# First floor of each batch and value copies moved to ScalarE in an attention and expert layer

### Which function is being tuned?

```python
inner = -einsum(q_hyp[..., :1], k_hyp[..., :1]) + einsum(q_hyp[..., 1:], k_hyp[..., 1:])
mdot = maximum(-inner, 1.0 + 1e-06)                  # the "floor"
dist = arccosh(mdot)                                 # sqrt, sqrt, sum, log
scores_hyper = -(dist * dist) / curv_k               # square, scaled by head
scores = (1.0 - alpha) * scores_euclid + alpha * scores_hyper
attn = softmax(where(causal, scores, -inf)) * spike_mask
y = einsum('bhts,bhsd->bhtd', attn, v)
```

### What was edited?

The floor of chunk 0 of every batch leaves DVE. ScalarE computes `relu(score - M_MIN*HS*HS)` from PSUM, and the small constant that the relu drops comes back in the biases of the two roots (`edge`). The copies of the values into `vone` leave GpSimd for ScalarE. In ScalarE's step the floor of the next batch stands behind the log of chunk 3, ahead of the copy of the fifth maxima (`evac_max(s - 1, 4)`), and the copies of the values behind the log of chunk 1. TensorE issues the product of floor 0 ahead of `turn(b, bpar, 3)` instead of behind it. On DVE `normalise` moves behind the sixth maximum.

```diff
@@ TensorE @@
-                        pe.wait_ge(w_ok, at * NC_ + n + 1)
+                        if n == 0:
+                            pe.wait_ge(wa_ok, at + 1)
+                        else:
+                            pe.wait_ge(w_ok, at * (NC_ - 1) + n)
...
                     attend(b, bpar, 1)
+                    produce(s + 1, 1 - par, build, True, 0, free=(s, users[-2]))
                     turn(b, bpar, 3)
-                    produce(s + 1, 1 - par, build, True, 0, free=(s, users[-2]))
                     turn_max(b, bpar, 4)
@@ ScalarE @@
+            def values(b, par):
+                if b >= 2:
+                    act.wait_ge(pv_ok, (b - 1) * HALVES)
+                for t in range(TB):
+                    last = nc.scalar.activation(
+                        vone[:, par, t, :, 0:D],
+                        proj[:, b * TB + t, VI:VI + C].rearrange("p (h d) -> p h d", d=D), ACT.Copy)
+                last.then_inc(val_ok, 1)
...
+                        low, high = 0.0, 1.0
+                        if c == 0:
+                            act.wait_ge(wa_ok, s + 1)
+                            low, high = edge[:, 1:2], edge[:, 2:3]
...
                     log(s, par, c)
                     if has_two and c == 1:
                         feature_y(s - 2)
+                    if c == 1:
+                        values(s, par)
+                    if c == 3 and s + 1 < NB:
+                        floor(s + 1)
                     if has_prev and c < 4:
                         evac_max(s - 1, c + 1)
...
+            def floor(s):
+                act.wait_ge(m_ps, s * NC_ + 1)
+                if s > 0:
+                    act.wait_ge(zp_ok, (s - 1) * ZP + 1)
+                nc.scalar.activation(zb[:, 0, :], score[0][:, :], ACT.Relu, bias=edge[:, 0:1]).then_inc(wa_ok, 1)
@@ VectorE @@
-                    low(0)
                     low(1)
                     square(b, bpar, 0)
...
                     add_roots(s, par, 5)
+                    top(5)
                     if has_two:
                         normalise(s - 2)
-                    top(5)
                     return
```

More of the change, by code:

```diff
@@ L54, in sandwich @@
     NC_ = len(CHUNKS)
+    LEAST = (M_MIN - 1.0) * HS * HS
     HALVES = 2 * NC_
@@ L117, in sandwich @@
         sc1 = sb("sc1", [P, 4])
+        edge = sb("edge", [P, 3])
         mu = sb("mu", [P, NT])
@@ L274, in sandwich @@
         v_ok = sem("v_ok")
+        val_ok = sem("val_ok")
         opd_ok = sem("opd_ok")
@@ L277, in sandwich @@
         w_ok = sem("w_ok")
+        wa_ok = sem("wa_ok")
+        edge_ok = sem("edge_ok")
         s1_ok = sem("s1_ok")
@@ L392, in _ @@
                     turn_operands(i * 2 + par, par, EUC)
-            sp.wait_ge(v_ok, 2 * NB)
+            sp.wait_ge(v_ok, NB)
+            sp.wait_ge(val_ok, NB)
             sp.dma_start(wouts, wout).then_inc(wc_in, 16)
@@ L541, in factors @@
                                       acf[:, ds(b * TB, TB), :]).then_inc(v_ok, 1)
[L543 to L550, removed]
             MS = 4
@@ L589, in step @@
                     add_roots(s, par, 1)
-                    values(s, par, True)
                     pool.wait_ge(fac_ok, 2)
@@ L623, in step @@
                     vectors(s + 2)
-                if work:
-                    values(s, par, False)
             for b in range(2):
@@ L850, in attend @@
                     reuse(pe, yev_ok, b)
-                    pe.wait_ge(v_ok, 2 * b + 2)
+                    pe.wait_ge(val_ok, b + 1)
                 for j in range(2):
@@ L1196, in step @@
                             act.wait_ge(t_ps, (s - 2) * HALVES + 2 * c + 2)
-                        act.wait_ge(w_ok, s * NC_ + c + 1)
-                        nc.scalar.activation(za[:, par, c, :], zb[:, c, :], ACT.Sqrt,
+                        low, high = 0.0, 1.0
+                        if c == 0:
+                            act.wait_ge(wa_ok, s + 1)
+                            low, high = edge[:, 1:2], edge[:, 2:3]
+                        else:
+                            act.wait_ge(w_ok, s * (NC_ - 1) + c)
+                        nc.scalar.activation(za[:, par, c, :], zb[:, c, :], ACT.Sqrt, bias=low,
                                              scale=0.5 / (HS * HS)).then_inc(s1_ok, 1)
                         act.wait_ge(s1_ok, s * NC_ + c + 1)
-                        nc.scalar.activation(zb[:, c, :], zb[:, c, :], ACT.Sqrt, bias=1.0,
+                        nc.scalar.activation(zb[:, c, :], zb[:, c, :], ACT.Sqrt, bias=high,
                                              scale=0.5 / (HS * HS)).then_inc(s_ok, 1)
@@ L1235, in step @@
                     evac_max(s - 1, 5)
+            def floor(s):
[3 more added lines that the diff above has]
+                nc.scalar.activation(zb[:, 0, :], score[0][:, :], ACT.Relu, bias=edge[:, 0:1]).then_inc(wa_ok, 1)
             lengths_root(1)
             factors(1)
+            act.wait_ge(edge_ok, 3)
+            floor(0)
             act.wait_ge(xs_zero, 16)
+            act.wait_ge(const_ok, CONSTS)
             steps(act, step)
@@ L1435, in factors @@
                 dve.wait_ge(fac_ok, part + 1)
+            V.memset(edge[:, 0:1], -M_MIN * HS * HS).then_inc(edge_ok, 1)
+            V.memset(edge[:, 1:2], 0.5 * LEAST / (HS * HS)).then_inc(edge_ok, 1)
+            V.memset(edge[:, 2:3], 1.0 + 0.5 * LEAST / (HS * HS)).then_inc(edge_ok, 1)
             bias_x(0, 0)
@@ L1477, in square @@
                 dve.wait_ge(l_ok, b * NC_ + c + 1)
-                dve.wait_ge(v_ok, 2 * b + 1)
+                dve.wait_ge(v_ok, b + 1)
                 for h, col, width in heads_of(c):
@@ L1551, in step @@
                     if kind == "floor":
-                        floor(s, c, score[pos % 2], has_prev)
+                        if c > 0:
+                            floor(s, c, score[pos % 2], has_prev)
                     else:
```

### What does the profiler show before the change?

How to read it: one execution, slowest core, us unless ns; L and a number is a source line. 1 busy time by engine, 2 the same in 40 slices (tenths; PEclk the granted TensorE clock), 3 DMA queues, 4 the chain that set the end, 5 groups by cost and what they waited for, 6 DMA issues and landing times. The chain is left out here.

```text
span 954.4 us, 16686 instructions
## 1 busy us (share of the span) xinstructions
PE 625.5 (66%) x5210; PEld 503.4 (53%) x5210; DVE 746.0 (78%) x2356; ACT 585.0 (61%) x868; POOL 607.3 (64%) x1097
## 2 busy tenths in 40 slices
PE   2560148878887887888787887889907107676640
PEld 1230016656666765766675665667807006676640
DVE  5798798999999999999999899987565302655661
ACT  3551698798788789779778779864352002544340
POOL 3170467877787887787788687551271575778653
PEclk9785559999999999999998999989955557978985
DMA  8240011221311211211212121104000127344300
GB/s 261 72 89 0 0 22 24 41 28 23 46 23 23 46 23 24 46 23 26 43 34 27 31 36 33 24 6 110 2 0 1 65 105 257 96 129 142 116 19 13
DMA packets 88071, 50.79 MB, mean 53 GB/s; under 512 B 69404, under 2 KB 82079, under 8 KB 87985
## 3 DMA queue, kind: packets, MB, share of 16 engines
q1 hardware_dynamic: 81968, 32.82, 15.9%
q0 software_dynamic: 6016, 16.92, 5.3%
HBM read 21.12 MB, written 12.35 MB: 35 GB/s over the span
## 5 line engine op out<-in xcount | busy, mean ns | idle before, releaser
L1481 DVE SCALAR_TENSOR_TENSOR za<-za,acb 128x256 f32<-128x256 f32 (+1 forms) x512 | 200.7, 456 | 1.9 <-POOL acb L540 1.9
L1492 DVE CUSTOM_DVE_ANT_0 za<-score,za 128x256 f32<-128x256 f32 (+1 forms) x512 | 148.3, 352 | 3.0 <-DVE za L1481 1.3
L781 PE MATMUL score<-opd 32*128 32x256 f16 (+1 forms) x1024 | 79.4, 254 | 98.9 <-DVE zb L1459 94.5
L862 PE MATMUL yps<-pt,vone 128*72 128x128 f32 x1024 | 132.7, 286 | 0.0
L1459 DVE TENSOR_SCALAR zb<-score 128x1024 f32<-128x1024 f32 x96 | 113.6, 1216 | 16.4 <-PE score L781 16.3
L862 PEld LDWEIGHTS yps<-pt,vone 128*72 128x72 f32 x1024 | 120.5, 150 | 8.8 <-issue 4.9
L581 POOL TENSOR_TENSOR za<-za,zb 128x1024 f32<-128x1024 f32 x32 | 75.0, 2364 | 73.2 <-ACT zb L1201 42.1
L840 PE MATMUL tra<-ident,za 128*128 128x128 f32 x768 | 120.9, 282 | 0.0
L781 PEld LDWEIGHTS score<-opd 32*128 32x128 f16 x1024 | 30.4, 94 | 141.9 <-DVE zb L1459 119.8
L835 PE MATMUL tra<-mrow,pick 128*128 128x256 bf16 (+1 forms) x512 | 76.0, 253 | 42.0 <-ACT pt L1171 16.5
L1201 ACT ACTIVATE zb<-zb 128x1024 f32<-128x1024 f32 x96 | 101.5, 1057 | 3.0
(11 more groups left out here) (218 smaller groups left out, 1360.9 us busy)
## 6 DMA issues: line engine op xcount, KB each, us to landing
rows_d<-za SPq DMA_DIRECT2D x1, 5280.0 KB, 21.3
za<-rows_d SPq DMA_DIRECT2D x10, 528.0 KB, 3.8
za<-in_w,zb POOLq DMA_INDIRECT x40, 3.8
out_x<-zb,za POOLq DMA_INDIRECT x40, 2.3
xin<-in_x SPq DMA_DIRECT2D x1, 512.0 KB, 4.8
opd<-stk SPq DMA_TRANSPOSE x32, 4.4
rows_d<-big,zb POOLq DMA_INDIRECT x32, 2.4
big<-in_wo SPq DMA_DIRECT2D x1, 256.0 KB
```

The costliest lines, as they stand in the source:

```text
L781: last = nc.tensor.matmul(bank2[:, col:col + width], opd[32 * r:32 * r + 32, par, kind, 0, tt, g, :], opd[32 * r:32 * r + 32, par, kind, 1 ...
L862: last = nc.tensor.matmul(yps[0:YW, col:col + P], vflat[:, par, t, first:first + YW], weights_of(b, k)[:, n, :], start=(k == 0 and n == 0) ...
L1481: last = V.scalar_tensor_tensor(v, v, acb[:, par, tt * H + h:tt * H + h + 1], v, ALU.mult, ALU.mult)
L1492: last = V.tensor_tensor_reduce(out=v, in0=bank2[:, col:col + width], in1=v, scale=1.0, scalar=-3.0e38, op0=ALU.add, op1=ALU.max, accum_ou ...
```

### What were the times without the change?

| | before |
|---|---|
| median of 3 runs, us | 961.96 (956.49 to 964.39) |
| profiled execution, us | 956.25, span 954.4 |
| VectorE (DVE) busy, whole span | 746.0 us (78%) |
| ScalarE (ACT) busy | 585.0 us (61%) |
| GpSimd (POOL) busy | 607.3 us (64%) |
| TensorE (PE) busy | 625.5 us (66%) |
| 350 to 410 us of the span: DVE, PE, ACT, POOL busy | 59.44, 50.12, 49.77, 48.06 us of 60 |
| floor, L1459 on DVE | 96 times, 1216 ns each |
| root, L1201 on ACT | 96 times, 1057 ns each |

### What was predicted before the run?

It took VectorE as the bound (944 us if it alone counted), but floor 1's chain as cancelling the 18.3 us saving. Chain growth of at most 4.5 us and 2 to 3 us back were summed as about -2 us: 960 us, 948 to 969.

### Faster or slower?

The edit cost 2.0% of the run time.

| | before | after |
|---|---|---|
| median, us | 959.23 (4 runs) | 975.21 (4 runs, 971.86 to 977.22) |
| ratio to before | | 1.0198, 95% interval 1.0154 to 1.0241 |
| profiled execution, us | 956.25, span 954.4 | 977.22, span 975.4 |
| DVE, ACT, POOL, PE busy, us | 746.0, 585.0, 607.3, 625.5 | 720.6, 611.7, 597.0, 633.9 |
| mean period of a step, us | 34.71 | 36.22 |

The kernel became slower by 2%. The period is the distance between two table loads of ScalarE that open the log half of a step, the mean of the 12 periods from the load at about 207 us on. The 14 periods from the load at about 138 us on are 485.2 us together before and 505.8 after: 20.6 of the 21.0 us by which the span grew. VectorE did 25 us less, as the change intended. Ratios leave out runs more than 1.5% above the fastest run of the same kernel, which concerns the last experiment alone.

A forecast was written before the change was run, and what follows sets the result against it.

The forecast's parts named there:

- floor 1 is tied to a chain which VectorE's saving doesn't shorten: Chunk 1's floor waits for ScalarE's maxima copy and exponentials, then TensorE's transposes and product; 1.22 us saved becomes about as much idle.
- VectorE at 59.44 of 60 us busy (350 to 410 us): Sign that VectorE bounds the kernel where the change acts; with VectorE alone counting, the saving gives 944 us.
- The prediction's other case: Chain gives way a little, transposes come earlier, two thirds of 18.3 us gained: 949 us; chance 0.22 for over 1% faster.
- the floors' 18.3 us: On VectorE, one floor of 1.22 us a batch removed over the 15 steps that have a batch before them.
- ScalarE's floor falls into its wait: ScalarE's new floor, about 1.06 us, fits its 1.43 us wait for the turned fifth maxima.
- the chain grows by 0 to 0.3 us a step: The chain through ScalarE and TensorE to floor 1 perhaps lengthens by this much a step, at most 4.5 us in all.
- moving the copies of the values gives 2 to 3 us back: Copies leave GpSimd, where two took 0.70 us beside VectorE's squares; a tenth or two of a microsecond a step returns.
- The sum of "about -2 us": Net of all terms over the whole kernel, stated beside the forecast of 960 us.
- So the chain becomes no shorter, and perhaps 0 to 0.3 us a step longer: Conclusion from ScalarE's floor fitting its wait and TensorE's work before the turn of the maxima staying the same in sum.

The follow-up runs named there:

- the last experiment: Copies of the values alone moved to ScalarE, floor and orders as before, against the kernel before: median 964.34 us of 10 runs, ratio 1.0019 (0.9968 to 1.0069).

### Why was the prediction wrong?

**The main cause.** Relieved of a floor, VectorE frees the PSUM buffers earlier, and TensorE runs ahead of ScalarE. The change so made TensorE idle for about 2.5 us a step just ahead of the transposes of chunk 0, which ScalarE waits for, and there its granted clock fell to half (0.50). In nine of the 13 full steps from about 170 to 625 us this took in all of those transposes: 2.65 us up to the next turn of maxima instead of 1.42; in four of the nine it lasted long enough to slow the work behind as well. In the other four steps it began near their end (1.60 to 1.70 us) and took in the work behind, up to the third turn of maxima (5.6 to 5.7 instead of 4.3 us). The mean step grew from 34.71 to 36.22 us. With eight useless matmuls a step in that gap, and nothing else altered, the changed kernel took 952.85 instead of 975.21 us, against 955.13 for the kernel before. So all of the loss, and somewhat more, is the clock's.

**That floor 1 is tied to a chain which VectorE's saving doesn't shorten: right.** From the copy of the fifth maxima to floor 1 it was 2.91 us before and 2.90 after, and VectorE's waiting for that product went from 12.1 to 51.9 us. With the floor of chunk 0 cut away in the kernel before, 20 us of VectorE's work, the time stayed at 956.52 against 954.88 us. VectorE at 59.44 of 60 us busy (350 to 410 us) looked like the bound, yet wasn't: in no kernel was one of these full steps shorter than 34.19 us, whatever VectorE did. Its own work is nearly as long: in the kernel before a step of 34.20 us has VectorE idle for 0.11 us, and another of 34.20 us for 1.16. The prediction's other case, two thirds of the floors' 18.3 us gained (949 us as printed; 12.2 us less are 950), didn't occur either: no step came below those 34.19 us.

**That ScalarE's floor falls into its wait: right.** With the relu of 1.12 us in it, 0.43 of the 1.43 us of waiting for the fifth maxima were left.

**That the chain grows by 0 to 0.3 us a step: right for the work, as the two kernels with a filled gap show.** The shortest steps are 34.49 us in the changed kernel with the useless matmuls, and 34.19 in the kernel before with the same matmuls. Of these 0.30 us, about 0.20 are the two roots of chunk 0, whose bias is now a column of `edge` (from the views of the lines of the two roots after: minimum, median and maximum ns, first and last start):

```profile
L1210 ACT ACTIVATE za<-zb x80: 1038/1041/1057, 105.7 to 642.0; 128x1024 f32<-128x1024 f32 x80
...
L1210 ACT ACTIVATE za<-zb,edge x16: 1147/1148/1149, 99.1 to 631.6; 128x1024 f32<-128x1024 f32 x16
...
L1213 ACT ACTIVATE zb<-zb x80: 1056/1057/1062, 106.8 to 643.0; 128x1024 f32<-128x1024 f32 x80
L1213 ACT ACTIVATE zb<-zb,edge x16: 1147/1149/1152, 100.2 to 632.8; 128x1024 f32<-128x1024 f32 x16
```

The other 0.10 us lie between the turns of the fourth and fifth maxima, where the product was moved in. The Trainium skill, "ScalarE: Activation LUTs", section "What ACT_TABLE_LOAD costs", puts such a pointer operand at about 93 ns; the trace has 107 ns for the first root and 92 for the second.

**That moving the copies of the values gives 2 to 3 us back: wrong.** With them back on GpSimd and the rest as after, 974.72 against 975.21 us. VectorE's first eight squares did get faster, from 3.1 to 3.2 us in 7 of the 13 steps before (2.2 to 2.7 in the others) to 2.2 in all after, but with the copies back on GpSimd they took 2.2 as well: they had moved past GpSimd's work, as floor 1 came later. And VectorE's gain is worth nothing where a ring without VectorE sets the time. The sum of "about -2 us" also took the chain as unchanged: with the terms as given, 0 to 4.5 us longer and 2 to 3 us back, it lies between 3 us faster and 2.5 us slower.

**The step that failed: "So the chain becomes no shorter, and perhaps 0 to 0.3 us a step longer".** It added up durations at their old values, put the clock of TensorE at nothing, and took a VectorE that is early as harmless. The chain became 1.51 us a step longer, 21 us in all. An early VectorE frees the PSUM buffers early, TensorE computes the last score products early (before: ending 1.86 us behind the table load; after: ending 0.19 us ahead of it), and then has nothing to do until ScalarE's exponentials. 1.12 us of these 2.05 answer to VectorE's maxima, which begin 5.07 instead of 3.95 us ahead of the load. The rest fits the attention product between, which ran at full clock after (1.91 instead of 3.17 us), less a new wait of 0.65 us for GpSimd's terms of the maxima. This goes for all steps: after, the attention product took 1.91 us in all 13, and the clock fell behind it. Before, in six of the 13, the clock fell on the attention product (3.0 to 3.5 us), the gap was 0.4 to 0.5 us, and the transposes ran at the full clock. The signs were in the profile before: 4 of its 13 steps had the slow transposes, with periods of 35.5 to 36.8 us beside 34.2, after gaps of 1.4 to 2.4 us. Giving VectorE 1.22 us of extra work ahead of the first maxima put the fall of the clock back onto the attention product in 12 of the 13 steps, closed the gap there to 0.4 to 0.5 us, and took the changed kernel from 975.21 to 956.47 us.

By the Trainium skill, "TensorE: Matmul & The Clock Gate", section "Part 1: The HAM clock gate (the "warmup" mystery)", the array's clock has two levels, 1.2 and 2.4 GHz, and recent activity is what holds the upper one; the traces agree: the granted clock is 0.50 or 1.00 in every recorded stretch, and with the gap filled it was 1.00 during the transposes of all 13 steps.

**What stays open.** Why the changed kernel lost the clock in all 13 steps (gaps of 2.4 to 2.6 us), while the kernel before with floor 0 cut away kept it in 5 of 13 (gaps of 1.4 to 2.3 us in these, 1.9 to 2.4 in the others), wasn't separated. So VectorE's earliness is needed for the loss, as its extra work took the loss away, but it isn't shown to be enough: without floor 0 the kernel before took 956.52 us, no more than with it. The changed kernel wasn't run without the moved product, nor without the longer roots.

### What carries over to other kernels?

Before you take work from an engine that is 99% busy, look for a second ring of equal length: find two steps of which one has that engine waiting, and compare their periods; here both were 34.2 us, one with VectorE idle for 0.11 us and one for 1.16. Then ask what the relieved engine will start earlier, and where TensorE will idle because of it: if the next thing behind that gap is on the ring, half the clock is paid there. A few matmuls into an unused bank are a cheap test of it, and here a gain by themselves: in the kernel before, with VectorE and ScalarE untouched, they gave 947.17 against 955.13 us.

### What did the runs show of the hardware?

- TensorE's clock was at half for 3.4 us at a time (374.6 to 378.0 before, 357.4 to 360.8 after), in some steps for 6.8. Where in the step it falls counts more than how long it is low: between 160 and 660 us it was low for 44.4 us before (profiled at 956.25 us), for 54.6 us in the changed kernel with 1.22 us more on VectorE (955.97 us), and for 64.9 us in the changed kernel (977.22 us).
- A gap of 2.36 us was followed by full-speed transposes in two steps of the kernel before and by slow ones in others (gaps of 2.31 to 2.37). The length of the gap doesn't decide alone.
- The same eight squares of 128x128 on VectorE took 3.12 us while GpSimd worked beside them on `vec` and `vone` (before, 364.01 us) and 2.18 us where it was idle (after, 377.09 us). Which of GpSimd's operations slows them wasn't separated, and it changed nothing in the time here.
